# A two-layer decoder with routed experts: the second of two streams moved half a group behind the first

### What does this kernel compute?

```python
x = _layernorm(x + self_attention(x))                      # 1 head of 128
x = _layernorm(x + cross_attention(x, ctx))                # 16 heads of 8
x = _layernorm(x + experts_0(x))                           # 64 experts of 88, top 6, capacity 64, and a shared one of 176
x = _layernorm(x + self_attention_1(x))                    # 1 head
x = _layernorm(x + cross_attention_1(x, ctx))              # 16 heads
x = _layernorm(x + ffn_1(x))

def ffn_1(src):                                            # relative-position attention, then experts
    x = _layernorm(src, g1, b1)
    q, k, v = heads(x @ wq), heads(x @ wk), heads(x @ wv)  # 16 heads of 8
    p = heads(pe @ wp)                                     # 127 relative positions
    att = softmax((q . k + shifted(q . p)) * scale)
    src = src + (att . v) @ wo
    x2 = _layernorm(src, g2, b2)
    sel = sigmoid(x2 @ sel_w)                              # top 4 of 32 experts
    gate = (one_hot(idx, 32) * scores[..., None]).sum(-2)
    h = relu(einsum('bsd,edh->bseh', x2, keys))            # all 32 experts, dense
    return src + einsum('bseh,ehd,bse->bsd', h, values, gate)
```

### Which lines change?

Every hardware loop over the groups is written out. One order of turns, `FIRST_ORDER` for stage A and `SECOND_ORDER` for stage C, is made from estimated lengths of the turns, with stream 1 starting half a group's sum later, and all engines (SyncE and GpSimd too) follow it through `weave`. Semaphores that both streams shared in one order are split per stream, as are the loads of the context and of the expert rows. The dense experts of stage C run per stream, on 2 tiles and 256 columns at a time, spread over 23 of a stream's 30 turns in the next group; those of the last group take two per turn, with more PSUM banks. The matmuls that only keep TensorE busy stay, two in each turn. Scatters of stage A go out two per turn in the stream's next group, and the ring of norm buffers grows from 4 to 8. Left out below are the waits that are only renamed per stream.

```diff
+FIRST = [1.6, 2, 2.2, 4, 1.2, 2.5, 2.5, 3.6, 3, 3.6, 3, 2, 1.2, 4, 1.2, 1.5, 4, 3.5]
+SECOND = [7, 1.2, 1.6, 2, 2.2, 4, 1.2, 2, 2.5, 3.6, 3, 3.6, 3, 2, 1.2, 8, 1.8, 2, 2.5, 3, 3, 6, 3, 6, 3, 2, 1.2, 5, 1.2, 4]
+T_FIRST, T_SECOND = len(FIRST), len(SECOND)
+
+
+def order(lengths, behind):
+
+    left = [list(lengths) * GROUPS + list(b) for b in behind]
+    clock = [sum(lengths) / STREAMS * s for s in range(STREAMS)]
+    found = []
+    while any(left):
+        s = min((s for s in range(STREAMS) if left[s]), key=lambda s: clock[s])
+        clock[s] += left[s].pop(0)
+        found.append(s)
+    return found
+
+
+FIRST_ORDER = order(FIRST, ([2.6] * 6, []))
+SECOND_ORDER = order(SECOND, ([2] * 24, [2] * 24))
+
+
+def weave(chains, turns, sides=None):
+
+    active, turns = [], list(turns)
+    while turns or active:
+        if turns and turns[0] not in active:
+            s = turns.pop(0)
+            active.append(s)
+            if sides is not None:
+                next(sides[s], None)
+        for s in list(active):
+            if next(chains[s], "over") != "step":
+                active.remove(s)
...
-        MOE_BANKS = (6,), (7,)
-        LAST_BANKS = (6, 0), (7, 1)
+        def hidden_bank(g, s, e):
+
+            return 6 if g < GROUPS - 1 else (0, (3, 6)[e % 2])[s]
+
+        def output_bank(g, s, e):
+
+            return 7 if g < GROUPS - 1 else ((1, 2)[e % 2], (4, 5, 7)[e % 3])[s]
+
+        def spread(e):
+
+            return (e + 1) * MOE_TURNS // (E1 + 1) - e * MOE_TURNS // (E1 + 1)
+
+        def close(e):
+
+            return 1 if e % 2 else 0
+
+        def groups(make, s):
+
+            for g in range(GROUPS):
+                yield from make(g, s)
+                yield
+
+        def filled(turns, fill):
+
+            for _ in range(turns):
+                fill()
+                yield
+
+        def along(make, s, fill=None):
+
+            for turn in range(T_SECOND):
+                if fill is not None:
+                    fill(s)
+                yield
+            for g in range(GROUPS):
+                last = g == GROUPS - 1
+                m = make(g, s, close if last else spread)
+                for turn in range(T_SECOND if not last else E1 // 2 + 8):
+                    next(m)
+                    yield
...
         def pe_xT(pe, u_ready, s, src, use, bk):
-            once(pe, *u_ready, s)
+            pe.wait_ge(*u_ready)
             for t in range(ST):
                 last = nc.tensor.transpose(tiles(bk)[:, t, :], src[:, ST * s + t, :], ident)
-            last.then_inc(sem("xT_mm"), 1)
+            last.then_inc(sem(f"xT_mm{s}"), 1)
         def pe_self(pe, L, u, s, src):
...
-        def pe_warm(turns):
-
-            for i in range(turns):
-                pe_fill(2)
-                yield
-
-        def pe_moe(pe, g, hidden, output):
-
-            n = len(hidden)
-
-            pe.wait_ge(F1("sexp"), g * 2 + 2)
+        busy = {}
+
+        def free(pe, bk):
+            if bk in busy:
+                pe.wait_ge(*busy[bk])
+
+        def pe_moe(pe, g, s, plan):
+
+            _, tk = mine(s)
+            n = g * E1
             for e in range(E1 + 1):
                 if e < E1:
-
-                    pe.wait_ge(F1("he_ready"), g * E1 + (e + 3 - n))
-                    mm(bank(hidden[e % n]), keys[:, e, :], xT2[:], start=True, stop=True).then_inc(F1("he_mm"), 1)
+                    bk = hidden_bank(g, s, e)
+                    if not g and not e:
+                        pe.wait_ge(sem("kv_in"), 32)
+                    if g == GROUPS - 1 and not e:
+                        pe.wait_ge(F1("gate_ready"), STREAMS * g + s + 1)
+                    free(pe, bk)
+                    mm(bank(bk)[:, 0:SW], keys[:, e, :], xT2[:, tk], start=True, stop=True).then_inc(F1("he_mm", s), 1)
+                    busy[bk] = (F1("he_ready", s), n + e + 1)
                 if e:
-                    pe.wait_ge(F1("he_ready"), g * E1 + (e + 2))
-
-                    pe.wait_ge(F1("acc_done"), g * E1 + (e + 2 - n))
-                    for t in range(GT):
-                        last = mm(PS[:, output[(e - 1) % n], t * D:(t + 1) * D], he[:, (e - 1) % 2, t * P:(t + 1) * P],
+                    bk = output_bank(g, s, e - 1)
+                    pe.wait_ge(F1("he_ready", s), n + e)
+                    free(pe, bk)
+                    for t in range(ST):
+                        last = mm(bank(bk)[:, t * D:(t + 1) * D], he[:, (e - 1) % 2, SW * s + t * P:SW * s + (t + 1) * P],
                                   values[:, e - 1, :], start=True, stop=True)
-                    last.then_inc(F1("ye_mm"), 1)
+                    last.then_inc(F1("ye_mm", s), 1)
+                    busy[bk] = (F1("acc_done", s), n + e)
+                for _ in range(plan(e)):
+                    yield
+            while True:
                 yield
-                if e % 2:
-                    yield
         @block.tensor
         def _(pe):
-
-            pe.sem_inc(F1("ye_mm"), 2)
             pe.wait_ge(sem("w_in"), 16 * N_WLOAD)
             mm(PS[:, 0, 0:REL], wm["rp"], co["pe"][:, 0:REL], start=True, stop=True).then_inc(sem("rp_mm"), 1)
             mm(PS[:, 1, 0:D], wm["s1q"], wm["s1k"], start=True, stop=True).then_inc(sem("qk_mm"), 1)
             pe.wait_ge(sem("pexp_ready"), HH)
             pe.wait_ge(sem("setup"), 1)
-            with pe.Fori(0, GROUPS) as g:
-                alternate(lambda s: pe_first(pe, g, s), pe_warm(WARM_TURNS))
+            weave([groups(lambda g, s: pe_first(pe, g, s), s) for s in range(STREAMS)], FIRST_ORDER,
+                  [filled(GROUPS * T_FIRST + 6, lambda: pe_fill(2)) for s in range(STREAMS)])
             pe.wait_ge(R0("xr_done"), 2 * GROUPS + 2)
@@ -608,21 +660,25 @@
             pe.wait_ge(sem("yb_ready"), PAIRS)
-            pe.wait_ge(sem("y_in1"), 16)
+            early = [T_SECOND]
+
+            def fill_early(s):
+                if early[0] > 0:
+                    pe_fill(2)
+                early[0] -= s == 0
+
+            pe.wait_ge(sem("y_in0"), 16)
             pe_fill(24)
-            alternate(lambda s: pe_second(pe, 0, s), pe_warm(LATE_WARM_TURNS))
-            pe.wait_ge(sem("kv_in"), 32)
-            with pe.Fori(0, GROUPS - 1) as g:
-                alternate(lambda s: pe_second(pe, g + 1, s), pe_moe(pe, g, *MOE_BANKS))
-            run_all(pe_moe(pe, GROUPS - 1, *LAST_BANKS))
+            weave([groups(lambda g, s: pe_second(pe, g, s), s) for s in range(STREAMS)], SECOND_ORDER,
+                  [along(lambda g, s, plan: pe_moe(pe, g, s, plan), s, fill_early) for s in range(STREAMS)])
...
-            n = len(hidden)
+        def act_moe(a, g, s, plan):
+
+            tl, tk = mine(s)
+            n = g * E1
             for e in range(E1 + 1):
                 if e < E1:
-                    a.wait_ge(F1("he_mm"), g * E1 + (e + 1))
-
-                    a.wait_ge(F1("ye_mm"), g * E1 + (e + 1))
-                    act(he[:, e % 2, :], bank(hidden[e % n]), ACT.Relu).then_inc(F1("he_ready"), 1)
+                    a.wait_ge(F1("he_mm", s), n + e + 1)
+                    if n + e > 1:
+                        a.wait_ge(F1("ye_mm", s), n + e - 1)
+                    act(he[:, e % 2, tk], bank(hidden_bank(g, s, e))[:, 0:SW], ACT.Relu).then_inc(F1("he_ready", s), 1)
+                for _ in range(plan(e)):
+                    yield
+            yield
+
+            once(a, sem("fin_ready"), g, s)
+            a.dma_start(out_v[:, g * GT + ST * s:g * GT + ST * (s + 1), :], acc[:, tl, :]).then_inc(sem(f"out_done{s}"), 16)
+            while True:
                 yield
-                if e % 2:
-                    yield
...
-        def dve_moe(d, ch, g, output):
-            n = len(output)
-
-            d.wait_ge(F1("gate_ready"), g * 2 + 2)
+        def dve_moe(d, ch, g, s, plan):
+
+            n = g * E1
             for e in range(E1 + 1):
+                if e == 1:
+                    once(d, F1("gate_ready"), g, s)
                 if e:
-                    d.wait_ge(F1("ye_mm"), g * E1 + (e + 2))
-
-                    d.wait_ge(F1("acc_done"), g * E1 + (e + 1))
-                    for t in range(GT):
-                        last = V.scalar_tensor_tensor(acc[:, t, :], PS[:, output[(e - 1) % n], t * D:(t + 1) * D],
-                                                      gate[:, t, e - 1:e], acc[:, t, :], ALU.mult, ALU.add)
-                    last.then_inc(F1("acc_done"), 1)
+                    d.wait_ge(F1("ye_mm", s), n + e)
+                    if n + e > 1:
+                        d.wait_ge(F1("acc_done", s), n + e - 1)
+                    for t in range(ST):
+                        i = ST * s + t
+                        last = V.scalar_tensor_tensor(acc[:, i, :], bank(output_bank(g, s, e - 1))[:, t * D:(t + 1) * D],
+                                                      gate[:, i, e - 1:e], acc[:, i, :], ALU.mult, ALU.add)
+                    last.then_inc(F1("acc_done", s), 1)
```

(151 more changed lines are left out.)

242 lines of the change are left out of this document (89 added, 153 removed).

### Where does the old version spend its time?

The page is one execution under the profiler, slowest core; times in us unless marked ns, Lnnn a source line. Parts: engine busy times, 40 slices in busy tenths (PEclk is TensorE's granted clock), DMA queues, the critical chain, the costliest instruction groups (busy, mean ns, idle before and its releaser), DMA issues.

```text
span 1087.5 us, 16710 instructions
## 1 busy us (share of the span) xinstructions
PE 809.4 (74%) x5848; PEld 535.5 (49%) x5892; DVE 622.6 (57%) x1896; ACT 373.3 (34%) x722; POOL 169.0 (16%) x196
## 2 busy tenths in 40 slices
PE   4877787877477476785786985679687678697897
PEld 3554554545166244253554554456435455444575
DVE  5565555655022355646566586656577657568566
ACT  2524333252024052521253632244442126353232
POOL 0027063260736201001001001000101000100100
PEclk9999999999789698966898995699897589899699
DMA  9401010000374500530000260000081000032000
GB/s 332 170 23 30 0 39 1 20 1 0 107 230 115 203 31 2 207 102 0 1 2 1 97 212 11 1 0 2 1 268 50 2 1 1 1 138 94 10 1 11
DMA packets 43167, 68.50 MB, mean 63 GB/s; under 512 B 24348, under 2 KB 33306, under 8 KB 41947
## 3 DMA queue, kind: packets, MB, share of 16 engines
q1 hardware_dynamic: 35355, 65.79, 18.5%
q0 software_dynamic: 5632, 0.77, 0.5%
q10 hardware_dynamic: 2112, 1.05, 0.3%
HBM read 39.56 MB, written 39.26 MB: 72 GB/s over the span
## 4 chain that ended last, share of the span: by engine, by line
PE 53%; DVE 26%; issue 8%; ACT 5%; POOL 4%; DMA 3%; DVEq 0%; SPq 0%; POOLq 0%; ACTq 0%
PE PS L550 10%; PE PS L544 9%; PE PS L527 7%; DVE mx L930 4%; DVE work L931 4%; PE PS L425 3%; DVE acc L1063 3%; PE PS L410 3%; DVE work L928 3%; PE PS L419 2%; PE PS L390 2%; POOL rstd L1241 2%; PE PS L319 2%; PE PS L370 2%; ACT work L669 2%
## 5 line engine op out<-in xcount | busy, mean ns | idle before, releaser
L1063 DVE SCALAR_TENSOR_TENSOR acc<-PS,gate,acc 128x128 f32<-128x128 f32 x512 | 143.9, 343 | 130.1 <-PE PS L550 130.0
L550 PEld LDWEIGHTS PS<-late,land 128*128 128x128 f32 x1024 | 144.4, 207 | 105.1 <-issue 104.2
L527 PE MATMUL PS<-warm_b,ones_b 128*128 128x512 bf16 x476 | 152.0, 419 | 27.7 <-DMA yrows<-made_rows 17.5
L550 PE MATMUL PS<-late,land 128*128 128x128 f32 x1024 | 147.8, 291 | 30.2 <-DVE acc L1063 30.2
L544 PE MATMUL PS<-xT,late 128*128 128x512 f32 x256 | 153.3, 685 | 18.8 <-ACT land L730 13.6
L1241 POOL TENSOR_TENSOR rstd<-ve,half 128x2 f32<-128x2 f32 x64 | 43.8, 701 | 794.7 <-DVE ve L832 794.7
L730 ACT ACTIVATE land<-PS 128x512 f32<-128x512 f32 x128 | 77.0, 602 | 127.9 <-PE PS L544 127.8
L1248 POOL DMA_INDIRECT taken_rows<-tab,dest x96 | 93.8, 978 | 91.8 <-DVE dest L1003 64.1
L669 ACT ACTIVATE work<-work 128x1024 f32<-128x1024 f32 x48 | 51.0, 1064 | 143.3 <-DVE work L931 143.3
L419 PE MATMUL PS<-cst,work 128*128 128x128 f32 x384 | 55.8, 292 | 38.7 <-ACT work L669 38.7
L625 ACT ACTIVATE xT<-PS 128x256 f32<-128x256 f32 x48 | 18.5, 385 | 192.0 <-PE PS L319 192.0
(11 more groups left out here) (176 smaller groups left out, 1086.6 us busy)
## 6 DMA issues: line engine op xcount, KB each, us to landing
relbuf<-big SPq DMA_DIRECT2D x16, 1016.0 KB, 4.6
work<-in_w SPq DMA_DIRECT2D x24, 352.0 KB, 5.0
big<-relbuf SPq DMA_DIRECT2D x32, 256.0 KB, 4.1
made_rows<-yrows SPq DMA_DIRECT2D x4, 1536.0 KB, 16.1
yrows<-made_rows SPq DMA_DIRECT2D x8, 768.0 KB, 7.1
ctx<-in_ctxT SPq DMA_DIRECT2D x16, 256.0 KB
late<-taken_rows SPq DMA_DIRECT2D x8, 402.0 KB, 6.9
taken_rows<-yrows SPq DMA_DIRECT2D x2, 1536.0 KB, 7.6
```

Source lines behind the costliest of these rows:

```text
L527: mm(bank(bk), ones_b[:], warm_b[:], start=True, stop=True)
L550: last = mm(PS[:, output[(e - 1) % n], t * D:(t + 1) * D], he[:, (e - 1) % 2, t * P:(t + 1) * P], values[:, e - 1, :], start=True, stop=True)
L1063: last = V.scalar_tensor_tensor(acc[:, t, :], PS[:, output[(e - 1) % n], t * D:(t + 1) * D], gate[:, t, e - 1:e], acc[:, t, :], ALU.mult, ...
```

### How fast was the old version?

| what | before |
|---|---|
| time, median of 3 (lowest to highest) | 1086.51 us (1082.85 to 1087.13) |
| the profiled execution: its time, its span | 1089.28 us, 1087.5 us |
| mean granted TensorE clock | 0.874 |
| TensorE matmul busy (PE) | 809.4 us, 74% |
| TensorE weight load busy (PEld) | 535.5 us, 49% |
| VectorE busy (DVE) | 622.6 us, 57% |
| ScalarE busy (ACT) | 373.3 us, 34% |
| GpSimd busy (POOL) | 169.0 us, 16% |
| chain that ended last | PE 53%, DVE 26%, issue 8%, ACT 5%, POOL 4%, DMA 3% |

### What happened to the run time?

Run time went up by 14.8%.

| what | before | after |
|---|---|---|
| time, median of 4 (lowest to highest) | 1086.82 us (1082.85 to 1092.08) | 1250.24 us (1240.33 to 1253.02) |
| ratio to before, 95% interval | 1 | 1.148 [1.140, 1.156] |
| mean granted TensorE clock | 0.874 | 0.841 |
| PE, DVE, ACT busy | 809.4, 622.6, 373.3 us | 906.2, 648.0, 408.0 us |

The kernel became 15% slower, by 163 us.

What follows compares the result with a forecast made beforehand. The prediction took latency as the last stage's limit, neither engine full because both streams are in the same phase. 1086.5 - 28 - 12 + 70 - 66 - 10 gave about 1040, with added expert latency 1045 us, range 1000 to 1100.

Steps and rivals of the forecast that it cites:

- A group of the last stage falls from 172 to 153 us: Last stage: overlapping the streams shortens each group from 172 to 153 us, for 3.5 groups, a gain of 66 us.
- one more expert latency per stream and turn: Experts of the last stage: an added latency takes some gain back, moving the forecast from about 1040 to 1045 us.
- TensorE executes in order and each stream stalls it at its own places, so groups don't shrink, about 1120 us: Both stages, strongest way to slower: the 76 us are not won, about 1120 us; slower was given 0.23.
- Each stage pays half a group, 70 us net, and the overlap pays back 76: Both stages: extra half groups cost 52 us (last) and 18 us (first); shorter groups gain 66 and 10 us.
- Only stream 1's half of the last experts runs alone, 28 us less: End of the last stage: the last experts' 57 us alone shrink to stream 1's half, a sure gain of 28 us.
- Half the scatters stand behind the first stage, 12 us less: After the first stage: 12 scatters instead of 24 stand before the expert rows' loading, a sure gain of 12 us.

### Why was the prediction wrong?

The measured time is 1250 us, 15% above before, where 1045 us and a gain of 4% were forecast. The main cause is the split of the dense experts per stream (2 tiles and 256 columns at a time instead of 4 tiles and 512): made alone, with both streams in phase and the order of work as before, it took the kernel from 1093.7 to 1208.2 us, and a group of the last stage from 171 to 208 us.

Put back part by part, the kernels form a row, in us: 1087 before; 1094 with loops written out, semaphores per stream and a larger ring (about 12 of the 1094 are filling matmuls that this version lost in the first stage); 1208 with the experts split as well; 1215 with the new order of turns and the new places of the experts' pieces (ahead of a turn) and of the scatters; 1250 with stream 1 half a group behind. The steps do not simply add in another order. Without the split, the new places cost 59 us (1153 against 1094, and some 12 more with the lost filling matmuls counted), with it only 6; and where the places are new already, the split costs 66 us (1149 against 1215) instead of 114.5. Either alone loses much, and the split alone loses nearly as much as both.

**"A group of the last stage falls from 172 to 153 us", with "one more expert latency per stream and turn" put at 5 us for the whole kernel: this step failed, and most of the error is here.** The group took 199 us, and the split that this term stands for costs 114.5 us by itself. The forecast reckoned with full and empty stretches of the engines and took the experts' work as all but fixed. But a piece of them is a round trip, matmul, relu on ScalarE, second matmul, gated sum on VectorE, through one PSUM bank for the hidden and one for the output values, and in the first three groups both streams share these two banks. The split makes 256 such trips out of 128.

In the three groups in which the experts run beside attention, 96 trips are added, and the split alone took them from 514 to 623 us: 109 us, or 1.1 us for each. In the last stretch, where the last 32 are added, the experts run without attention and with more banks, and the time from the last attention sum to the end went only from 73 to 79 us, 0.2 us for each. So a trip has no fixed price; it was dear where it was threaded between the turns of two other chains. The 109 us are 60 us of longer busy time of TensorE (446 instead of 386 us, for equal arithmetic) and 49 us of more idle time. Its waits for the relu and the gated sum rose by more than that, from 39 to 119 us (54.1 + 64.9 against 8.6 + 30.2); in part they replace other waits, as the one for a layer norm (29.6 us) that is no longer among its longest.

A part of the longer busy time can be read from the shortest records of the two matmuls, in ns min/median/max: the one of 512 columns before, and the two halves after.

```profile
L544 PE MATMUL PS<-xT,late x256: 592/595/1222, 503.8 to 1077.3; 128*128 128x512 f32 x128
```

```profile
L595 PE MATMUL PS<-xT,late x512: 378/383/797, 513.9 to 1242.9; 128*128 128x256 f32 x171
```

Half the columns cost 0.38 us, not 0.30: some 0.165 us of each (2 x 0.378 - 0.592) do not depend on the columns. Back to back they overlap and cost nothing: in the last stretch of the changed kernel, where experts run alone, 0.86 us per expert and stream (20 us for 139 instructions, 6 to a piece) is half of the 1.75 us per expert of before. Beside attention they do show: in the three groups the split has 192 more of these records, 192 x 0.165 = 32 us, and the first expert matmul was busy 31 us longer (147.2 against 116.1). The second one, with as many records of the same size in both, was busy 34 us longer (145.5 against 111.8); whether because fewer of them follow each other without a gap or because of the lower granted clock, these runs do not separate.

"TensorE: Matmul & The Clock Gate" of the Trainium skill gives, under "Single matmul latency", (398 + N) / 2.4 ns for a single bf16 matmul of N columns at full clock. These are float32; with N taken twice, a factor fitted to these rows, the formula makes 379 and 593 ns, beside 378 and 592 in the trace.

**"TensorE executes in order and each stream stalls it at its own places, so groups don't shrink, about 1120 us": right in direction, too small.** This was the way to the slower side, given less than a quarter. Groups did not stay at their length, they grew by 25 us (174 to 199, from the same sum of each kernel). The stalls exist: a relu that was ready waited 4.8 us behind the other stream's exponential, and TensorE with it. But this queue position is not a cost of its own. With the relu moved ahead of the exponential the kernel took 1249.9 us; TensorE's wait for the relu fell from 84.3 to 13.0 us, and its wait for the gated sum rose from 16.0 to 83.6. The likely reading, which no run isolates, is that the three queues are coupled through one common order, so that the wait moves to whichever link comes next.

**"Each stage pays half a group, 70 us net, and the overlap pays back 76": in the first stage the cost was near, and the gain was in neither.** Starting stream 1 half a group later took the otherwise equal kernel from 1214.6 to 1250.2 us. In the first stage the last rows came 22 us later (289.2 to 311.2), against 18 of cost and 10 of gain forecast. In the last stage the time from its first sum of expert rows to the end grew by 31 us (828.5 to 859.3), where a fall of 42 was forecast (52 of cost, 28 and 66 of gain). The group went from 204 to 200 us, measured on stream 0. With the experts of three groups left out it went the other way, from 147 to 157 us: there the two attention programs, laid out of phase, hinder each other more than they fill gaps. The norms of one stream do meet the matmuls of the other, as forecast, and with the experts in that is worth 4 us a group net. The forecast's cost also has a slip: half groups of 60 us at both ends in place of one of 86 make 2 x 60 - 86 = 34 us, not 52 (its 18 for the first stage is 2 x 25 - 32), so its own terms give 1027 us, further from what was measured.

**"Only stream 1's half of the last experts runs alone, 28 us less": right.** From the last attention sum to the end it took 43 us instead of 69, 26 us less. (With the split and the streams in phase it took 81.)

**"Half the scatters stand behind the first stage, 12 us less": right for that stretch,** 80.5 instead of 94.7 us. But the forecast did not see that scatters two by two stand before the powers of the layer norms on GpSimd. With both streams in phase VectorE waited 13.3 us for these powers in the second half of the first stage, against 2.8 before, and with the scatters and the filling matmuls in their old places that stage ended 13 us earlier (283.6 to 270.1); the two were not put back apart. In the changed kernel, with the offset, one such wait of 4.6 us was left.

**The common order itself was not priced at all.** It puts a piece of the experts, with a wait for TensorE, between two steps of a layer norm. With the experts on 4 tiles and streams in phase, the pieces put behind the turns again brought a group of the last stage from 188 to 171 us. The rule that lets one stream begin a turn while the other is in its norm is not to blame for the whole: undone, 1216.7 against 1214.6 us, with the first stage 6 us shorter and a group of the last one 3 us longer.

What stays open: how the 1.1 us per added trip divides between the doubled number of waits, the two pieces in one turn that 66 pieces in 46 turns force, the two banks that both streams share, and the lower granted clock; and whether the offset would pay with experts on 4 tiles, which would need the hidden inputs of two groups at once. No run changed any of these alone.

### What carries over to other kernels?

Before cutting a piece of side work in half so that it fits a new order, count its round trips between engines and not only its columns: here 96 more of them beside attention cost 1.1 us each, more than any overlap gave back, and 32 more where the experts ran alone cost 0.2 us each. In this kernel, work that passed three engines through single banks did best in large pieces placed after a turn, and not between the steps of another chain. And when a stage is limited by waits, measure how much a group shrinks with the filler work left out, before paying half a group of start and end for the overlap.

### What did the runs show of the hardware?

Filling matmuls that compute nothing were worth their place: where they were missing in the second half of the first stage, the granted clock averaged 0.70 (between the 1.2 and the 2.4 GHz level) instead of 0.96. TensorE was busy as long (102.2 and 102.1 us) with 714 matmul records as with 827, and that half, otherwise the same, took 12 us longer (it ended at 282.8 instead of 270.1 us).

Over the three middle groups the granted clock was 0.81 with the split and 0.86 without it, with TensorE idle 176.5 and 127.7 us, so a part of the longer busy time of the split is likely the lower clock; how large a part these runs do not separate.
